# A graph layer in split fp32r on one core: tile 0 inverted alone, chunk 1 half unsplit, and low products of chunks 16 to 63 issued one chunk later

**Profile.** The page is one execution under the profiler, slowest core; times in us unless marked ns, Lnnn a source line. Parts: engine busy times, 40 slices in busy tenths (PEclk is TensorE's granted clock), DMA queues, the critical chain, the costliest instruction groups (busy, mean ns, idle before and its releaser), DMA issues.

```text
span 730.9 us, 8351 instructions
## 1 busy us (share of the span) xinstructions
PE 725.2 (99%) x3181; PEld 597.2 (82%) x3181; DVE 671.2 (92%) x553; ACT 540.8 (74%) x392; POOL 57.9 (8%) x35
## 2 busy tenths in 40 slices
PE   8999999999999999999999999999999999999998
PEld 5888888888888888888888888888888888888886
DVE  6999999999999999988999999999999999999995
ACT  5888787888778888777777666677666766677763
POOL 0000000000000000001010220112202121012200
PEclk9999999999999999999999999999999999999999
DMA  9999999999999999998999999999999999999991
GB/s 365 419 420 420 420 390 423 408 399 407 391 416 374 417 378 413 362 397 335 420 420 383 402 390 383 389 389 374 394 385 384 405 371 388 386 382 405 369 386 65
DMA packets 42919, 281.82 MB, mean 386 GB/s; under 512 B 5280, under 2 KB 5792, under 8 KB 10112
## 3 DMA queue, kind: packets, MB, share of 16 engines
q1 hardware_dynamic: 41680, 277.37, 95.5%
q0 software_dynamic: 1200, 3.93, 1.3%
HBM read 277.02 MB, written 4.26 MB: 385 GB/s over the span
## 4 chain that ended last, share of the span: by engine, by line
PE 98%; DMA 1%; ACT 0%; SPq 0%; DVE 0%; issue 0%
PE bank L478 32%; PE bank L472 32%; PE bank L469 32%; DMA raw<-adj_in 1%; PE bank L508 0%; PE bank L491 0%; PE bank L506 0%; PE bank L489 0%; PE bank L507 0%; PE bank L490 0%; ACT a_hi L248 0%; DVE strip_sb L458 0%; SPq L176 0%; PE bank L553 0%; SPq L185 0%
## 5 line engine op out<-in xcount | busy, mean ns | idle before, releaser
L336 DVE TENSOR_TENSOR a_lo<-raw,a_hi 128x2048 fp32r<-128x2048 f32 (+1 forms) x265 | 587.5, 2233 | 45.0 <-PE bank L478 37.6
L248 ACT CAST a_hi<-raw 128x2048 fp32r<-128x2048 f32 (+1 forms) x265 | 488.2, 1851 | 169.6 <-PE bank L478 135.2
L469 PE MATMUL bank<-a_hi,h_hi 128*128 128x512 f32 x1020 | 273.0, 389 | 0.8 <-ACT a_hi L248 0.8
L478 PE MATMUL bank<-a_lo,h_hi 128*128 128x512 f32 x1020 | 272.9, 389 | 0.0
L472 PE MATMUL bank<-a_hi,h_lo 128*128 128x512 f32 x1020 | 272.6, 389 | 0.0
L469 PEld LDWEIGHTS bank<-a_hi,h_hi 128*128 128x128 f32 x1020 | 191.3, 188 | 41.7 <-issue 1.4
L478 PEld LDWEIGHTS bank<-a_lo,h_hi 128*128 128x128 f32 x1020 | 191.1, 188 | 40.6 <-DVE a_lo L336 1.0
L472 PEld LDWEIGHTS bank<-a_hi,h_lo 128*128 128x128 f32 x1020 | 191.4, 188 | 39.8
L232 POOL PARTITION_BROADCAST base<-base x16 | 49.2, 3074 | 447.1 <-DMA base<-norms 336.2
L256 ACT ACTIVATE h<-base,shift,rstd 128x128 f32<-128x128 f32 x64 | 27.0, 484 | 1.0 <-DVE shift L367 1.0
L239 POOL DMA_DIRECT2D out<-strip_sb x15 | 8.5, 566 | 199.4 <-DVE strip_sb L408 199.4
(11 more groups left out here) (42 smaller groups left out, 87.4 us busy)
## 6 DMA issues: line engine op xcount, KB each, us to landing
raw<-adj_in SPq DMA_DIRECT2D x256, 1024.0 KB, 7.4
strip_sb<-x_t_in SPq DMA_DIRECT2D x16, 256.0 KB, 7.2
out<-strip_sb POOLq DMA_DIRECT2D x15, 256.0 KB, 6.8
base<-x_in SPq DMA_DIRECT2D x6, 512.0 KB, 8.4
base<-x_in SPq DMA_DIRECT2D x4, 256.0 KB, 7.1
base<-norms SPq DMA_DIRECT2D x16, 4.0 KB
out<-strip_sb SPq DMA_DIRECT2D x2, 128.0 KB, 1.8
w<-w_t_in SPq DMA_DIRECT2D x2, 64.0 KB, 6.5
```

What stands on the lines that cost most here:

```text
L248: nc.scalar.copy(a_hi[:, c % HI, part], raw[:, c % RAW, part]).then_inc(hi_ready, 1)
L336: nc.vector.tensor_tensor(a_lo[:, c % LO, part], raw[:, c % RAW, part], a_hi[:, c % HI, part].bitcast(F32), ALU.subtract).then_inc(lo_read ...
L469: nc.tensor.matmul(bank[:], h_hi[:, tile, :], a_hi[:, c % HI, n * BANK:(n + 1) * BANK], start=start, stop=False)
L478: mm = nc.tensor.matmul(bank[:], h_hi[:, tile, :], a_lo[:, c % LO, n * BANK:(n + 1) * BANK], start=False, stop=stop)
```

**Timings so far.**

| what | before |
|---|---|
| time, median of 3 runs | 733.22 us (732.72 to 733.25) |
| the profiled execution: its time / its span | 732.93 us / 730.9 us |
| TensorE matmuls (PE) | 725.2 us busy, 99%, x3181 |
| VectorE (DVE) | 671.2 us busy, 92%, x553 |
| ScalarE (ACT) | 540.8 us busy, 74%, x392 |
| DMA read from HBM | 277.02 MB, 385 GB/s over the span |
| chain that ended last | PE 98%, DMA 1% |
| granted TensorE clock | 1.00 in every stretch |
| all that PE waited for another engine | 2.8 us, the last of it before 12.1 us |

**Task.**

```python
def _layernorm(x, axis=-1, eps=1e-05):
    m = jnp.mean(x, axis=axis, keepdims=True)
    v = jnp.var(x, axis=axis, keepdims=True)
    return (x - m) / jnp.sqrt(v + eps)

# x: (8192, 128) f32, adj: (8192, 8192) f32, W: (128, 256) f32, b: (128,) f32
h = jnp.maximum(_layernorm(x), 0.0)
neigh = adj @ h
out = x + h @ W[:, :128].T + neigh @ W[:, 128:].T + b
```

**Patch.** Tile 0 has a normalisation batch of its own and tiles 1 to 3 the next; all later batches have four tiles. The second load of `x` is issued behind chunk 1 instead of ahead of it. Banks 2 and 3 of chunk 1 are multiplied unsplit in f32, so only its first half is cast and subtracted. Chunks are cast and subtracted in halves up to chunk 16 (before: 10). The high products run half by half. In chunks 16 to 63 the low products of a chunk are issued behind the high products of the next chunk. A new semaphore `high_used` frees `a_hi` together with `lo_ready`.

```diff
-BATCHES = [(0, 4), (4, 8), (8, 12), (12, 16)] + [(a, a + 8) for a in range(16, TILES, 8)]
+BATCHES = [(0, 1), (1, PER)] + [(a, a + PER) for a in range(PER, TILES, PER)]
-X_AT = {1: 1, 8: 2, 16: 3, 23: 4} | {2 * BATCHES[i][0] - 21: i for i in range(5, len(BATCHES))}
+X_AT = {2: 1, 8: 2, 16: 3} | {8 * g - 12: g for g in range(4, GROUPS)}
+GATHER = {8: (8, 10), 9: (10, 11), 10: (11, 12), 14: (12, 13), 16: (13, 14), 17: (14, 16)}
+GATHER.update({2 * a - 12 + 2 * n: (a + n, a + n + 1) for a in range(4 * PER, TILES, PER) for n in range(PER)})
+EPS_AT = {2: 4, 3: 10, 4: 17} | {i: 2 * BATCHES[i][0] - 6 for i in range(5, len(BATCHES))}
+INVERT_AT = {2: 5, 3: 12, 4: 19} | {i: 2 * BATCHES[i][0] - 5 for i in range(5, len(BATCHES))}
+NORMAL_AT = {t: 2 * a - 2 if t < a + PER // 2 else 2 * a - 1 for a, b in PARTS[3:] for t in range(a, b)}
-HALVED = 11
+WHOLE = ((0, PER), (2, PER))
+HALVED = 17
+DEFERRED = range(16, 64)
 def pieces(c):
-    return ((0, 2), (2, 4)) if c < HALVED else ((0, 4),)
+    return () if c == 0 else ((0, 2),) if c == 1 else ((0, 2), (2, 4)) if c < HALVED else ((0, 4),)
...
             def cast(c, first, last):
-                if c >= HI:
-                    act.wait_ge(chunk_used, c - HI + 1)
+                if c > HI:
+                    act.wait_ge(high_used, c - HI)
+                    act.wait_ge(lo_ready, count(c - HI))
...
             dve.wait_ge(x_loaded[0], 16)
-            gather(0, 4)
+            gather(0, 1)
             add_eps(0)
+            gather(1, 2)
             invert(0)
+            gather(2, 4)
+            add_eps(1)
+            normalised_lo(0)
+            invert(1)
+            normalised_lo(1)
             dve.wait_ge(x_loaded[1], 16)
-            gather(4, 5)
-            normalised_lo(0)
-            gather(5, 6)
-            normalised_lo(1)
+            gather(4, 6)
             low(1, 0, 2)
-            low(1, 2, 4)
             gather(6, 8)
...
-            def products(c, terms):
+            def whole(c, terms):
+                pe.wait_ge(raw_loaded[c % RAW], loads(c))
+                for n in range(*WHOLE[c]):
+                    tile, bank, start, _ = terms[n]
+                    mm = nc.tensor.matmul(bank[:], h[:, tile, :], raw[:, c % RAW, n * BANK:(n + 1) * BANK],
+                                          start=start, stop=False)
+                return mm
+
+            def high(c, terms):
                 for first, last in pieces(c):
-                    pe.wait_ge(hi_ready, count(c) - (last < PER))
+                    pe.wait_ge(hi_ready, count(c, last))
                     for n in range(first, last):
                         ... # h_hi x a_hi
-                for n, (tile, bank, _, _) in enumerate(terms):
-                    ... # h_lo x a_hi
+                    for n in range(first, last):
+                        ... # h_lo x a_hi
+                mm.then_inc(high_used, 1)
+
+            def low(c, terms):
                 for first, last in pieces(c):
-                    pe.wait_ge(lo_ready, count(c) - (last < PER))
+                    pe.wait_ge(lo_ready, count(c, last))
                     ... # h_hi x a_lo, raises chunk_used at its end
...
-                products(c, terms)
+                high(c, terms)
+                if c < len(WHOLE):
+                    whole(c, terms)
+                if c - 1 in DEFERRED:
+                    low(c - 1, before)
+                if c not in DEFERRED:
+                    low(c, terms)
+                before = terms
```

More of the change, by code:

```diff
@@ L43, with count @@
 LAST_BANKS = (1, 2)
-BATCHES = [(0, 4), (4, 8), (8, 12), (12, 16)] + [(a, a + 8) for a in range(16, TILES, 8)]
[L48 to L53, removed]
-X_AT = {1: 1, 8: 2, 16: 3, 23: 4} | {2 * BATCHES[i][0] - 21: i for i in range(5, len(BATCHES))}
-PARTS = [(0, 1), (1, 2), (2, 4)] + [(a, a + PER) for a in range(4, TILES, PER)]
+BATCHES = [(0, 1), (1, PER)] + [(a, a + PER) for a in range(PER, TILES, PER)]
[4 more added lines that the diff above has]
+INVERT_AT = {2: 5, 3: 12, 4: 19} | {i: 2 * BATCHES[i][0] - 5 for i in range(5, len(BATCHES))}
+PARTS = [(0, 1), (1, 2), (2, 4)] + [(a, a + PER) for a in range(PER, TILES, PER)]
 AHEAD = 2 * PER
-NORMAL_AT = {t: 2 * a - 2 if a < 4 * PER and t < (a + b) // 2 else 2 * a - 1 for a, b in PARTS[2:] for t in range(a, b)}
+NORMAL_AT = {t: 2 * a - 2 if t < a + PER // 2 else 2 * a - 1 for a, b in PARTS[3:] for t in range(a, b)}
 NORMS_AT = 122
 CONSTS_AT = 60
-HALVED = 11
+WHOLE = ((0, PER), (2, PER))
+HALVED = 17
+DEFERRED = range(16, 64)
 def pieces(c):
-    return ((0, 2), (2, 4)) if c < HALVED else ((0, 4),)
-def count(c):
-    return 2 * c if c < HALVED else c - 1 + HALVED
+    return () if c == 0 else ((0, 2),) if c == 1 else ((0, 2), (2, 4)) if c < HALVED else ((0, 4),)
+def count(c, last=PER):
+    return sum(len(pieces(k)) for k in range(c)) + sum(b <= last for _, b in pieces(c))
 def loads(c):
@@ L131, in graph_layer @@
         work = psum[WORK]
-        x_loaded = [sem(f"x_loaded{i}") for i in range(len(BATCHES))]
+        x_loaded = [sem(f"x_loaded{i}") for i in range(GROUPS)]
         consts_loaded = sem("consts_loaded")
@@ L156, in graph_layer @@
         lo_ready = sem("lo_ready")
+        high_used = sem("high_used")
         chunk_used = sem("chunk_used")
@@ L173, in _, with load_x @@
         def _(sp):
-            def load_x(i):
-                a, b = BATCHES[i]
-                sp.dma_start(base[:, a:b, :], x[:, a:b, :]).then_inc(x_loaded[i], 16)
+            def load_x(g):
+                sp.dma_start(base[:, g * PER:(g + 1) * PER, :], x[:, g * PER:(g + 1) * PER, :]).then_inc(x_loaded[g], 16)
             def load_chunk(c):
-                if c == RAW:
-                    sp.wait_ge(chunk_used, 1)
+                if RAW <= c < RAW + len(WHOLE):
+                    sp.wait_ge(chunk_used, c - RAW + 1)
                 elif c > RAW:
@@ L259, in high_of @@
             def high_of(t):
-                act.wait_ge(norm_ready, 1)
+                act.wait_ge(norm_ready, t + 1)
                 normal(h_hi[:, t, :], t).then_inc(h_hi_ready, 1)
             def full_of(t):
-                act.wait_ge(norm_ready, 1)
+                act.wait_ge(norm_ready, t + 1)
                 normal(h[:, t, :], t).then_inc(h_ready, 1)
@@ L294, in _ @@
             high_of(0)
+            root(1)
             high_of(1)
@@ L297, in _ @@
             cast(1, 0, 2)
-            cast(1, 2, 4)
+            normalise(2, 2)
+            normalise(3, 2)
             for c in range(2, CHUNKS):
@@ L301, in _ @@
                     cast(c, first, last)
-                for i in range(1, len(BATCHES)):
+                for i in range(2, len(BATCHES)):
                     if c == INVERT_AT[i]:
@@ L328, in low @@
                 part = slice(first * BANK, last * BANK)
-                dve.wait_ge(hi_ready, count(c) - (last < PER))
+                dve.wait_ge(hi_ready, count(c, last))
                 if c == 1:
@@ L411, in _ @@
             dve.wait_ge(x_loaded[0], 16)
-            gather(0, 4)
+            gather(0, 1)
             add_eps(0)
+            gather(1, 2)
             invert(0)
+            gather(2, 4)
[3 more added lines that the diff above has]
+            normalised_lo(1)
             dve.wait_ge(x_loaded[1], 16)
-            gather(4, 5)
-            normalised_lo(0)
-            gather(5, 6)
-            normalised_lo(1)
+            gather(4, 6)
             low(1, 0, 2)
-            low(1, 2, 4)
             gather(6, 8)
-            add_eps(1)
             for c in range(2, CHUNKS):
@@ L428, in _ @@
                     a, b = GATHER[c]
-                    for i in range(2, len(BATCHES)):
-                        if a == BATCHES[i][0]:
-                            dve.wait_ge(x_loaded[i], 16)
+                    dve.wait_ge(x_loaded[a // PER], 16)
                     gather(a, b)
-                for i in range(1, len(BATCHES)):
-                    if c == GATHERED.get(i):
+                for i in range(2, len(BATCHES)):
+                    if c == EPS_AT[i]:
                         add_eps(i)
@@ L470, in products @@
                                          start=start, stop=False)
-                for n, (tile, bank, _, _) in enumerate(terms):
-                    nc.tensor.matmul(bank[:], h_lo[:, tile, :], a_hi[:, c % HI, n * BANK:(n + 1) * BANK],
-                                     start=False, stop=False)
+                    for n in range(first, last):
+                        tile, bank, _, _ = terms[n]
+                        mm = nc.tensor.matmul(bank[:], h_lo[:, tile, :], a_hi[:, c % HI, n * BANK:(n + 1) * BANK],
+                                              start=False, stop=False)
+                mm.then_inc(high_used, 1)
+            def low(c, terms):
                 for first, last in pieces(c):
-                    pe.wait_ge(lo_ready, count(c) - (last < PER))
+                    pe.wait_ge(lo_ready, count(c, last))
                     for n in range(first, last):
@@ L512, in _ @@
```

(3 more changed lines are left out.)

**Estimate beforehand.** The prediction took TensorE to bound the kernel, at 2.72 us a chunk from 12 us on. It summed 733.2 - 0.6 (start) + 3.9 (six stalls from the deferral) = 736.5 us, range 734.3 to 738.3 us.

**After the run.** Run time went up by 0.53%.

| what | before | after |
|---|---|---|
| time, median | 733.22 us (732.72 to 734.38, 5 runs) | 737.24 us (736.61 to 737.75, 5 runs) |
| the profiled execution: its time / its span | 732.93 / 730.9 us | 737.72 / 735.7 us |

The ratio is 1.0053, 95% interval 1.0043 to 1.0064: 4.0 us slower. The profiled execution after is 4.8 us longer than that of before.

The account below looks back on a forecast made before the run.

Parts of the forecast that it names:

- TensorE takes 2.72 us a chunk from 12 us on and waits for nobody: From 12 us on TensorE bounds the kernel at 2.72 us a chunk; anything making it wait later is paid in full.
- Six stalls of 0.65 us, 3.9 us: Ahead of chunks 24, 32, 40, 48, 56 and 64 TensorE waits 0.65 us for h_lo, 3.9 us in all.
- The term for waking and loading weights: Within each stall ahead of those six chunks, TensorE needs some 0.25 us to wake and load weights.
- The start, 0.6 us gained: Chunk 1's cast no longer lands behind 256 KB of x, 0.6 us at 420 GB/s; 0.6 us gained.
- The forecast put this on VectorE: After the start VectorE, busy 9.83 of 10 us, hardly keeps up with an earlier TensorE; 0.6 us gain counted.
- Tile 0 inverted alone is not added: At the start h comes about 0.6 us earlier, but four unsplit banks end before chunk 1's cast; no gain added.
- Nothing else in the sum: Over the whole kernel, only the start's 0.6 us gain and the deferral's 3.9 us loss were counted.
- The sum, 736.5 us: Whole kernel: 733.2 - 0.6 + 3.9 = 736.5 us; chance 0.80 of being slower by over 0.2%.

**Why the kernel became slower, and what of the forecast held.**

**The main cause.** The kernel took 737.24 us against 733.22 us because issuing the low products of chunks 16 to 63 one chunk later costs 4.4 us: with that part alone taken out of the change it took 732.82 us, and with it alone added to the old kernel 739.35 us. The low products of these chunks are not late themselves: TensorE waits for none of them. What is late is `h_lo`: for the part of four tiles that begins with tile a, first wanted at chunk 2a, VectorE computes it behind the `a_lo` of chunk 2a-1. The buffer of that `a_lo` comes free with the low products of chunk 2a-3, and these now end where chunk 2a-1 begins, not a chunk earlier. From there VectorE needs 0.27 us to start, 2.20 us for `a_lo` and 0.69 us for `h_lo`, 3.16 us in all, while TensorE comes round every 2.72 us. With 0.10 us from the end of `h_lo` to the first matmul, and 0.10 us more by which the next chunk follows late, it loses 0.64 to 0.67 us at each of the six parts of four tiles, 3.9 us. The other 0.6 us of the deferral went where TensorE waited for casts, at chunk 17 and at chunks 36 and 37; without the deferral both are gone. Computing `h_lo` ahead of that `a_lo`, the same work in another order, gave back 3.1 us (734.17 us), and at five of the six places the stall was gone in its profiled execution; deferring only up to chunk 39, with three such places, gave back 2.3 us (734.95 us). With the rest of the old kernel around it each place cost 0.94 us and more, because a gather of 0.42 us stood in the same queue ahead of `h_lo`.

That an operation whose inputs are ready waits behind another on VectorE is visible in the trace: `h_hi` of tiles 12 to 15 was done at 71.16 us and `h_lo` started at 73.00 us, behind `a_lo`. The Trainium skill, page "PSUM — Partial Sum Buffer", section "Engine vs sequencer instructions", calls the queues of ScalarE, VectorE and GpSimd strict FIFO; by that rule `h_lo` cannot pass `a_lo`, and the trace agrees.

**The forecast, step by step.**

- TensorE takes 2.72 us a chunk from 12 us on and waits for nobody, and a wait is paid in full: the last held, and no gap was won back later. But in the old kernel TensorE did wait behind 12 us: two of its weight loads waited 0.37 and 0.40 us for `a_lo`, at 87.17 and 92.88 us, which cost 0.5 us. The total of matmul waits does not count those.
- Six stalls of 0.65 us, 3.9 us, ahead of chunks 24, 32, 40, 48, 56 and 64: held in place and size. The term for waking and loading weights was put at 0.25 us and no row was given for it; measured were the two times 0.10 us above. The step came from asking, for each thing that VectorE makes, when TensorE wants it, and not only for the low products that were moved.
- The start, 0.6 us gained: the size held in the profiled executions (0.54 us at chunk 16; 0.77 us in that without the deferral), its terms did not, so the agreement is in part luck. The cast of chunk 1 began 1.42 us earlier, not 0.6 us, and chunk 2 was 1.07 us ahead. Of that 0.4 us went at chunks 9 to 12, where casts waited up to 1.44 us for a load. The forecast put this on VectorE. Without the deferral the same code lost nothing there, and three other kernels with the same start did lose, so it varies between executions.
- Tile 0 inverted alone is not added: held. `h` came 0.96 us earlier, the products of chunk 0 only 0.10 us.
- Nothing else in the sum: this step failed. Besides the 0.6 us at the casts, 1.2 us went at chunks 122 to 134, where the norms are stored and read back through memory and the loads stop for it. The trip took 8.0 us against 6.4 us. It is not the deferral's, since without the deferral 1.39 us went there, and with the deferral alone nothing. The change gathers and inverts the last tiles at chunks 114 and 115, where it was 107 and 108, close ahead of the trip. With the trip four chunks later (and no deferral) the gaps were gone in the profiled execution (732.12 us). With the trip seven chunks earlier in the old kernel they appeared, 2.4 us in the profiled execution; its median rose by only 0.6 us, and the interval of its ratio holds 1. And with only chunks 16 to 39 deferred, the trip at the same distance behind the last inversion, only 0.15 us went. So with the rest of the change and the trip behind chunk 122 three of four profiled executions lost over 1 us; that the distance causes it is suspected, not shown.
- The sum, 736.5 us, missed the median by only 0.7 us partly by luck: it left out 1.8 us of losses, and also the 0.5 us that the old kernel lost at chunks 29 and 31 and the new one does not. In the two profiled executions the difference was 4.8 us, where the forecast had 3.3 us.

Left open: how much of the trip's loss each median holds, what makes the trip longer, and whether the change without its deferral is faster than the old kernel at all (732.82 us, an interval that holds 1).

**What to carry to other kernels.**

When a consumer is moved later so that a producer gets more time, look at what the moved work releases: here the buffer came free a chunk later, and everything queued behind its next use was late, even things the move was not about. List for the in-order engine what follows the released operation and when each result is wanted, and put the result wanted first at the head. Compare a round trip through memory that stops the loads in the profiles before and after, even when the change does not touch it: here it took 8.0 us instead of 6.4 us.

**What the runs showed of the hardware that was not expected.**

Storing two arrays of 32 KB and having the receipt took from 6.4 to 9.2 us from the issue of the first store to that of the read-back, in one profiled execution of each of eight kernels (6.4 and 6.4 us in two without gaps, 6.9 us in two with 0.03 and 0.15 us of gaps, 7.7 to 9.2 us in the four with over 1 us). At the same place, behind the same gathers, it still took from 6.9 to 8.1 us. An idle time that the profile puts down to "issue" with TensorE's weight load idle 0.78 us was a wait for a VectorE result: `h_lo` ended at 73.69 us, and the load began 0.07 us later.
